# Row-by-row source fetches on the sync engine for eleven edge tiles, and the edges' bias added by VectorE

## The chip, the cores and the metric

One NeuronCore of a Trainium2 chip runs the whole kernel. The metric is the device time of one execution in microseconds (us), lower is better; of several runs the median counts.

## The reference, cut to what matters

100,000 nodes have 256 features each, and 25,000 edges, sorted by destination, connect them.

```python
def _L0_gnn_ref(feat, W1, W2, b, src, dst):
    out_deg = jnp.maximum(segment_sum(ones, src, num_segments=n), 1.0)
    in_cnt = segment_sum(ones, dst, num_segments=n)
    t1 = feat @ W1
    msg = t1[src] + feat[src] * feat[dst] @ W2
    scale = jnp.sqrt(out_deg[src]) * jnp.sqrt(out_deg[dst])
    agg = segment_sum(msg / scale[:, None], dst, num_segments=n)
    embed = jnp.where(in_cnt[:, None] > 0, t1 + agg, jnp.zeros_like(t1)) + b
    embed = leaky_relu(embed, negative_slope=0.01)
    return embed / jnp.maximum(norm(embed, axis=1), 1e-12)
x = _layernorm(x + _L0_gnn_ref(x, W1, W2, b, src, dst), axis=-1)
```

A node without an incoming edge gets a constant row added before its layer norm. Only nodes that are the destination of an edge need their sources, the two products with W1 and W2, the bias and the unit length.

## The kernel before, in words

**Dense part.** All rows of `x` go through 98 chunks of 128 x 8 rows, as if no node had an edge. In `dense_step(c)` SyncE (SP) loads chunk c + 3 into one of 7 slots of `xy`, after the slot's store has landed; VectorE (DVE) adds the constant row (L707) and takes the row statistics (L764); ScalarE (ACT) applies them (L478) and issues the store (L494). The first steps also count out-degrees with TensorE (PE) matmuls of one-hots, and ACT writes their roots to a table in HBM.

**Edge part.** The edges lie in 197 tiles of up to 127 new edges (partition 0 carries the sum from the tile before), two tiles a pair, 99 pairs. Per tile GpSimd (POOL) issues five indirect DMAs of 128 indices each: the sources' rows into `xs` (L397, `gather_sources`), the destinations' rows into `xd` (L408, `gather_dests`), two look-ups of degree roots (L416, `look_up`), and at the end the scatter of finished rows to `out` (L427, `scatter`). `xs` holds 20 pairs, `xd` 34. A source gather of pair p waits on `s_sums` until TensorE has used the pair that held its buffer, p - 20.

Per pair, TensorE forms the carried sum of each tile (L912), the sums of sources over equal destinations (L923), turns the destinations (L936), and multiplies with W1 and W2 (`products`, 16 matmuls of L951 into a PSUM bank `ps_e[q]`). Ahead of these 16, one bf16 matmul of three rows of ones and the bias in three bf16 parts (L945) puts the bias into the bank. DVE builds the match matrix (L793, `match_keys`) from a row of keys `kr` that SP loads three pairs ahead (L313, `load_keys`, which waits for the match three pairs before); it adds and multiplies sums and turned rows (L804, L805, `combine`), applies the leaky slope (L846) and adds the scaled row (L865). ACT copies the bank to `z` (L550, `copy_emb`), copies the carried row into `xs` (L537, `carry`), squares (L560), and normalizes (L579, `edge_norm`), which raises `s_done` for the scatter.

**Order.** Each engine walks the same list `order`: dense steps, with the first 12 pairs put between dense steps 34 to 89, one every fifth step, then pairs 12 to 98. Work of pair q is spread over steps: SP issues the keys of q + 3 in step q, PE multiplies pair q - 3, DVE combines q - 2 and applies the slope to q - 5, ACT copies q - 4, normalizes q - 9. POOL has its own list: all first gathers, 394 look-ups (with ten pairs of source gathers between), a wait for the last stores of the dense part, and then per pair p two scatters, two source gathers of p + 28, two destination gathers of p + 32.

Of the kernel before, what the change touches and what calls it, by code (L numbers as in the profile page):

```python
# [19 lines left out]
def gnn_resnorm(nc, x, src, dst, w1, w2, b, out):  # L20
# [6 lines left out]
    ALU = mybir.AluOpType  # L27
    ACT = mybir.ActivationFunctionType
    P = 128
# [62 lines left out]
    LAST = 9  # L92

    def batch(k):
        return range(HT * k, min(HT * (k + 1), USED))
# [20 lines left out]
    with ctx:  # L116
# [13 lines left out]
        w_sb = sb("w_sb", [P, 2, KB, D])  # L130
        eps = sb("eps", [P, 1])
        ones3 = sb("ones3", [3, P], BF16)
        bias3 = sb("bias3", [3, 2, D], BF16)
# [33 lines left out]
        with ExitStack() as shared:  # L167
            iota_i = sb("iota_i", [P, LO + HC], I32, stack=shared)
            bb = sb("bb", [P, D], stack=shared)
            csq = sb("csq", [P, D], stack=shared)  # L170
            cst = sb("cst", [P, D], stack=shared)
            cn = sb("cn", [P, 4], stack=shared)
            split_f = sb("split_f", [1, 2, D], stack=shared)
            split_h = sb("split_h", [1, 3, D], BF16, stack=shared)
            rows_i = sb("rows_i", [P, 3, 2, P], I32, stack=shared)
            rows_f = sb("rows_f", [P, 3, 2, P], stack=shared)
            rows_k = sb("rows_k", [P, 2, P], stack=shared)
            cols_i = sb("cols_i", [P, 2, TILES], I32, stack=shared)
            hilo_i = sb("hilo_i", [P, 2, 2, TILES], I32, stack=shared)
            same = sb("same", [P, TILES], stack=shared)  # L180
# [72 lines left out]

        s_xsin = sems("s_xsin", 8)
        s_xdin = sems("s_xdin", 8)
        s_kr = sems("s_kr", NK)
# [6 lines left out]
        s_ab = sem("s_ab")  # L263
        s_emb = sem("s_emb")
        s_z = sem("s_z")
        s_leaky = sem("s_leaky")
# [24 lines left out]
        def sources_in(t):  # L291

            return s_xsin[t % 8], 16 * (min(t, USED - 1 - (USED - 1 - t) % 8) // 8 + 1)

# [6 lines left out]
        def _(sp):  # L301
# [26 lines left out]
            for k in range(3):  # L328
                sp.dma_start(rows_i[0:FULL, k, 1, :], shifted_rows(k, TOP + 1, FULL, P)).then_inc(s_rows, 16)
            sp.dma_start(bb[:, :], b.rearrange("(o d) -> o d", o=1).to_broadcast([P, D])).then_inc(s_bias, 16)  # L330
            sp.wait_ge(s_pads, 3)
# [17 lines left out]
            sp.dma_start(keys[0:P].rearrange("(t e) -> t e", e=P), rows_k[REST - 1:REST, 1, :]).then_inc(s_keys, 16)  # L349

            def dense_step(c):
                if is_chunk(c + AHEAD):
                    load(c + AHEAD)

            def pair_step(q):
                if is_pair(q + NK):
                    load_keys(q + NK)

            for kind, n in order:
# [17 lines left out]
        def _(pool):  # L377
# [11 lines left out]
            def gather_sources(p):  # L389
                if p >= XP:  # L390
                    pool.wait_ge(s_sums, p - XP + 1)
                for t in (2 * p, 2 * p + 1):
                    if t >= 8:
                        pool.wait_ge(s_xsin[t % 8], 16 * (t // 8))
                    if t >= USED:
                        continue
                    nc.gpsimd.indirect_dma_start(  # L397
                        xs[:, t % KX, :], None, x, bass.IndirectOffsetOnAxis(ap=rix[:, t, 0:1], axis=0)).then_inc(s_xsin[t % 8], 16)
# [67 lines left out]
        def _(act):  # L466
# [79 lines left out]
            def copy_emb(q):  # L546
                act.wait_ge(s_emb, q + 1)
                if q >= NZ:
# [69 lines left out]
        def _(dve):  # L618
# [7 lines left out]
            for k, pad in enumerate((PAD_SRC, PAD_DST, PAD_DST + 1)):  # L626
                nc.vector.memset(rows_i[FULL:P, k, 1, :], pad).then_inc(s_pads, 1)
            nc.vector.memset(look[:, USED:TILES, :], 1.0)
            dve.wait_ge(s_bias, 16)
            setup(nc.vector.tensor_copy(split_h[:, 0, :], bb[0:1, :]))  # L630
            nc.vector.scalar_tensor_tensor(out=cst[:, :], in0=bb[:, :], scalar=SLOPE, in1=bb[:, :],
                                           op0=ALU.mult, op1=ALU.max).then_inc(s_leakyb, 1)
            setup(nc.vector.tensor_tensor(split_f[:, 0, :], bb[0:1, :], split_h[:, 0, :], ALU.subtract))
            setup(nc.vector.tensor_copy(split_h[:, 1, :], split_f[:, 0, :]))
# [173 lines left out]
            def pair_step(q):  # L808
# [34 lines left out]
                if is_pair(q - 5):  # L843
# [3 lines left out]
                                                   in1=z[:, m % NZ, :, :].rearrange("p h d -> p (h d)"), op0=ALU.mult,  # L847
                                                   op1=ALU.max).then_inc(s_leaky, 1)
                if is_pair(q - 2):
                    combine(q - 2)  # L850
# [38 lines left out]
        def _(pe):  # L889
# [49 lines left out]
            def products(q):  # L939
# [3 lines left out]
                if q == first_on_cst:  # L943
                    pe.wait_ge(s_added, STEPS)
                nc.tensor.matmul(ps_e[q][:, :], ones3[:, :], bias3[:, :, :].rearrange("p h d -> p (h d)"),  # L945
                                 start=True, stop=False)
                for h in range(2):
                    acc = ps_e[q][:, h * D:(h + 1) * D]
                    for m in range(2):
                        for k in range(KB):  # L950
                            last = nc.tensor.matmul(acc, ab[:, q % NA, m, h, k, :], w_sb[:, m, k, :],  # L951
                                                    start=False, stop=(h == 1 and m == 1 and k == KB - 1))
                last.then_inc(s_emb, 1)
# [46 lines left out]
```

## Time and profile before

| what | value |
|---|---|
| median of 3 runs | 1270.57 us (1269.39 to 1272.21) |
| the profiled execution | 1268.3 us |
| its span | 1266.5 us |
| busy over the span | PE 60%, DVE 81%, ACT 68%, POOL 75% |
| granted TensorE clock, mean | 0.80 of full |

The span runs from the first to the last instruction that the profiler recorded. A busy share is a mean over the dense part (to about 646 us) and the pairs after it. Register, branch, semaphore and DMA-issuing instructions don't count as busy, so SP has no share of its own: its work is seen as DMA issues ("SPq"), and its waits in a list of its own. POOL's share counts the issue of an indirect DMA, but not the fixed pause behind each.

### The profile page before, as it was taken

Reading aid. Unit: us, or ns where it says so; the run is one execution under the profiler, and the core shown is the slowest. Engines: PE = TensorE matmul, PEld = TensorE weight load, DVE = VectorE, ACT = ScalarE, POOL = GpSimd, SP = SyncE. Lnnn points to the kernel's source line nnn. Section 1 sums busy time; section 2 is a strip of 40 time slices with the busy share of each in tenths; the row PEclk is TensorE's granted clock in tenths of the full one; section 3 lists DMA queues with packets and bytes.
Section 4 is the critical chain, followed back from the end, with each engine's and each line's share of the span. In section 5 each row is a group of like instructions: output and inputs, shape, how many; then the busy total and the mean of one; then the engine's idle time right before and its main releaser. Section 6 shows DMA issues by size and latency. Waiting matters only on the chain.

```text
span 1266.5 us, 16375 instructions
## 1 busy us (share of the span) xinstructions
PE 762.5 (60%) x3665; PEld 515.7 (41%) x3665; DVE 1030.2 (81%) x3336; ACT 866.7 (68%) x2192; POOL 953.5 (75%) x995
## 2 busy tenths in 40 slices
PE   3875000021123333333059999999999999999980
PEld 1442000010012222222036767666767766776760
DVE  6998999999999999999956666667666667666671
ACT  3797888878878877788875555655555665555561
POOL 7777777777777777777777777777777777777775
PEclk9897555555566666666669999999999999999995
DMA  8576999999999999999943333333433443333321
GB/s 292 176 280 239 354 416 410 387 403 379 383 393 377 384 361 365 367 354 342 338 143 96 103 109 113 113 116 117 117 117 118 120 122 120 119 119 118 109 94 68
DMA packets 87513, 292.91 MB, mean 231 GB/s; under 512 B 29265, under 2 KB 43962, under 8 KB 62584
## 3 DMA queue, kind: packets, MB, share of 16 engines
q1 hardware_dynamic: 32072, 116.46, 26.2%
q10 hardware_dynamic: 14368, 102.81, 19.5%
q0 software_dynamic: 40976, 72.60, 18.9%
q8 instruction: 30, 0.49, 0.2%
q14 instruction: 67, 0.55, 0.1%
HBM read 168.19 MB, written 128.72 MB: 234 GB/s over the span
## 4 chain that ended last, share of the span: by engine, by line
DVE 45%; PE 40%; DMA 5%; issue 3%; ACT 3%; POOL 3%; ACTq 0%; SPq 0%; POOLq 0%; DVEq 0%
PE ps L951 22%; DVE bst L764 16%; DVE xy L707 16%; PE ps L923 7%; PE ps L912 6%; DMA out_dram<-xd,six 4%; DVE oh_lo L685 3%; PE ps L936 3%; ACT xy L478 2%; PE ps L945 2%; POOL out_dram L427 2%; DVE oh_hi L683 1%; DVE var L754 1%; POOL xs L397 1%; DVE rstd L773 1%
## 5 line engine op out<-in xcount | busy, mean ns | idle before, releaser
L416 POOL DMA_INDIRECT look<-degree_root_table,tix x394 | 372.3, 945 | 120.1 <-issue 120.1
L478 ACT ACTIVATE xy<-xy,nmr,rstd 128x256 f32<-128x256 f32 (+1 forms) x783 | 404.3, 587 | 35.2 <-DVE nmr L728 25.3
L951 PE MATMUL ps<-w_sb,ab 128*128 128x256 f32 x1584 | 392.6, 404 | 0.0
L912 PE MATMUL ps<-xs,match 128*1 128x256 f32 x394 | 123.8, 397 | 415.8 <-ACT xs L537 262.3
L951 PEld LDWEIGHTS ps<-w_sb,ab 128*128 128x128 f32 x1584 | 310.1, 201 | 67.2 <-issue 24.6
L764 DVE BATCH_NORM_STATS2 bst<-xy 128x6 f32<-128x256 f32 (+1 forms) x783 | 282.8, 402 | 0.0
L427 POOL DMA_INDIRECT out_dram<-xd,six x197 | 197.8, 1004 | 60.1 <-issue 51.9
L397 POOL DMA_INDIRECT xs<-in_x_dram,rix x197 | 193.9, 984 | 60.5 <-issue 57.3
L707 DVE TENSOR_TENSOR xy<-xy,ps 128x2048 f32<-128x2048 f32 x98 | 222.5, 2270 | 0.0
L408 POOL DMA_INDIRECT xd<-in_x_dram,rix x182 | 173.3, 952 | 55.5 <-issue 55.5
L912 PEld LDWEIGHTS ps<-xs,match 128*1 128x1 f32 x394 | 17.3, 81 | 468.2 <-issue 467.5
L550 ACT ACTIVATE z<-ps 128x512 f32<-128x512 f32 x99 | 59.1, 597 | 188.1 <-PE ps L951 184.0
L819 DVE TENSOR_SCALAR nrc<-nrm 128x2 f32<-128x2 f32 x99 | 20.4, 206 | 140.4 <-ACT nrm L567 140.4
L923 PE MATMUL ps<-match,xs 128*128 128x128 f32 x792 | 117.3, 292 | 0.0
L923 PEld LDWEIGHTS ps<-match,xs 128*128 128x128 f32 x792 | 98.4, 195 | 44.1 <-issue 44.1
L537 ACT ACTIVATE xs<-ps 1x256 f32<-1x256 f32 x197 | 73.0, 371 | 57.8 <-PE ps L912 56.3
L804 DVE TENSOR_TENSOR ab<-ps,xdt 128x512 f32<-128x512 f32 x99 | 68.3, 690 | 49.4 <-PE ps L951 49.4
L579 ACT ACTIVATE xd<-xd,enm,ers 128x256 f32<-128x256 f32 x198 | 106.3, 584 | 0.0
L903 PE MATMUL ps<-oh_hi,oh_lo 128*128 128x392 f16 x394 | 75.3, 354 | 29.2 <-ACT oh_hi L505 17.0
L865 DVE SCALAR_TENSOR_TENSOR xd<-ps,unit,xd 128x256 f32<-128x256 f32 x198 | 83.5, 463 | 0.0
L560 ACT ACTIVATE sq<-ps 128x256 f32<-128x256 f32 x198 | 73.5, 371 | 7.0 <-DVE ps L846 3.8
L505 ACT ACTIVATE oh_hi<-iota_h,step_at 128x392 f16<-128x392 f16 x118 | 62.5, 608 | 16.2 <-DVE step_at L669 7.8
(84 smaller groups left out, 923.8 us busy)
## 6 DMA issues: line engine op xcount, KB each, us to landing
xy<-in_x_dram SPq DMA_DIRECT2D x97, 1024.0 KB, 9.3
out_dram<-xy ACTq DMA_DIRECT2D x97, 1024.0 KB, 9.0
kr<-edge_keys SPq DMA_DIRECT2D x99, 128.0 KB, 3.1
look<-degree_root_table,tix POOLq DMA_INDIRECT x394, 6.2
xs<-in_x_dram,rix POOLq DMA_INDIRECT x197, 3.0
out_dram<-xd,six POOLq DMA_INDIRECT x197, 2.4
xd<-in_x_dram,rix POOLq DMA_INDIRECT x182, 3.2
xy<-in_x_dram SPq DMA_DIRECT2D x1, 672.0 KB, 8.3
```

The costliest lines, as they stand in the source:

```text
L397: nc.gpsimd.indirect_dma_start(xs[:, t % KX, :], None, x, bass.IndirectOffsetOnAxis(ap=rix[:, t, 0:1], axis=0)).then_inc(s_xsin[t % 8], 16)
L408: nc.gpsimd.indirect_dma_start(xd[:, t % KD, :], None, x, bass.IndirectOffsetOnAxis(ap=rix[:, t, 1:2], axis=0)).then_inc(s_xdin[t % 8], 16)
L416: nc.gpsimd.indirect_dma_start(look[:, t, k:k + 1], None, table, bass.IndirectOffsetOnAxis(ap=tix[:, t, k:k + 1], axis=0)).then_inc(s_look ...
L427: nc.gpsimd.indirect_dma_start(out, bass.IndirectOffsetOnAxis(ap=six[:, t, 0:1], axis=0), xd[:, t % KD, :], None, bounds_check=last_row, o ...
L478: ins = nc.scalar.activation(xy[0:pc, slot, r, :], xy[0:pc, slot, r, :], ACT.Identity, scale=rstd[0:pc, slot, r:r + 1], bias=nmr[0:pc, slo ...
L579: ins = nc.scalar.activation(xd[:, t, :], xd[:, t, :], ACT.Identity, scale=ers[:, q % NS, h:h + 1], bias=enm[:, q % NS, h:h + 1])
L707: nc.vector.tensor_tensor(rows, rows, ps_cst[0:pc, :, :].to_broadcast([pc, rc, D]), ALU.add).then_inc(s_added, 1)
L764: ins = nc.vector.bn_stats(bst[0:pc, c % 2, r, :], xy[0:pc, slot, r, :])
L865: last = nc.vector.scalar_tensor_tensor(out=xd[:, t, :], in0=ps_e[m][:, h * D:(h + 1) * D], scalar=unit[:, m % NS, h:h + 1], in1=xd[:, t, ...
L912: nc.tensor.matmul(ps_c, match[:, t // 2 % NM, t % 2, 0:1], xs[:, t % KX, :], start=True, stop=True).then_inc(s_csum, 1)
L923: last = nc.tensor.matmul(ps_s[q % 2][:, at:at + P], xs[:, t % KX, k * P:(k + 1) * P], match[:, q % NM, h, :], start=True, stop=True)
L951: last = nc.tensor.matmul(acc, ab[:, q % NA, m, h, k, :], w_sb[:, m, k, :], start=False, stop=(h == 1 and m == 1 and k == KB - 1))
```

## The change

SP fetches the source rows of tiles 28, 30, 32 and 34 in dense steps 12 and on, 8 rows a step, and those of tiles 58, 80, 102, 124, 146, 168 and 190 in the pair steps from 12 on, 12 rows a step, one tile in 11 steps. It loads the node numbers in groups of up to 32 from `src` in HBM into registers, and issues one DMA of 1 KB a row with a register as its address. POOL issues no source gather for these eleven tiles. For pairs 12 to 98 TensorE's bias matmul is gone, the first of the W1 matmuls of each half starts the bank, and DVE adds the bias to the bank in place, ahead of `combine`; `copy_emb` waits for that add.

```diff
+    ROWS_DENSE = [2 * p for p in (14, 15, 16, 17)]
+    ROWS_PAIRS = [2 * p for p in range(29, 98, 11)]
+    BY_ROW = ROWS_DENSE + ROWS_PAIRS
+    FETCH_FROM, PER_DENSE, PER_PAIR, GROUP = 12, 8, 12, 32
...
+            def fetch_rows(n, tiles):
+                done = P * BY_ROW.index(tiles[0])
+                for k in range(fetched[0], min(fetched[0] + n, done + P * len(tiles))):
+                    i, e = k // P, k % P
+                    t = BY_ROW[i]
+                    if e == 0:
+                        if i >= 2:
+                            sp.wait_ge(s_xsrow[i % 2], 16 * TE * (i // 2))
+                        if t // 2 >= XP:
+                            sp.wait_ge(s_sums, t // 2 - XP + 1)
...
+                    if not rows:
+                        first = t * TE - 1 + e
+                        size = min(GROUP, P - e, 1024 - first % 1024)
+                        _, values = nc.values_load_multi_w_load_instructions(
+                            src[first:first + size].rearrange("(o e) -> o e", o=1), engines=[mybir.EngineType.SP],
...
+                        rows.extend(values)
+                    sp.dma_start(xs[e:e + 1, t % KX, :], x[bass.ds(rows.pop(0), 1), :]).then_inc(s_xsrow[i % 2], 16)
...
             def dense_step(c):
                 if is_chunk(c + AHEAD):
                     load(c + AHEAD)
+                if c >= FETCH_FROM:
+                    fetch_rows(PER_DENSE, ROWS_DENSE)
 
             def pair_step(q):
                 if is_pair(q + NK):
                     load_keys(q + NK)
+                if fetched[0] < P * len(BY_ROW):
+                    t = BY_ROW[fetched[0] // P]
+                    if t in ROWS_PAIRS and (fetched[0] % P > 0 or q >= t // 2 - XP + 3):
+                        fetch_rows(PER_PAIR, [t])
...
                 for t in (2 * p, 2 * p + 1):
-                    if t >= 8:
-                        pool.wait_ge(s_xsin[t % 8], 16 * (t // 8))
+                    if t in BY_ROW:
+                        continue
+                    if gathers_to(t - 8) > 0:
+                        pool.wait_ge(s_xsin[t % 8], 16 * gathers_to(t - 8))
...
             def copy_emb(q):
-                act.wait_ge(s_emb, q + 1)
+                if q < pairs_in:
+                    act.wait_ge(s_emb, q + 1)
+                else:
+                    act.wait_ge(s_biased, q - pairs_in + 1)
...
+                if is_pair(q - 4) and q - 4 >= pairs_in:
+                    m = q - 4
+                    dve.wait_ge(s_emb, m + 1)
+                    both = ps_e[m][:, :].rearrange("p (h d) -> p h d", h=2)
+                    nc.vector.tensor_tensor(both, both, bb[:, :, :].to_broadcast([P, 2, D]), ALU.add).then_inc(s_biased, 1)
                 if is_pair(q - 2):
                     combine(q - 2)
...
-                nc.tensor.matmul(ps_e[q][:, :], ones3[:, :], bias3[:, :, :].rearrange("p h d -> p (h d)"),
-                                 start=True, stop=False)
+                if q < pairs_in:
+                    nc.tensor.matmul(ps_e[q][:, :], ones3[:, :], bias3[:, :, :].rearrange("p h d -> p (h d)"),
+                                     start=True, stop=False)
...
                             last = nc.tensor.matmul(acc, ab[:, q % NA, m, h, k, :], w_sb[:, m, k, :],
-                                                    start=False, stop=(h == 1 and m == 1 and k == KB - 1))
+                                                    start=(q >= pairs_in and m == 0 and k == 0),
+                                                    stop=(m == 1 and k == KB - 1 and (h == 1 or q >= pairs_in)))
```

The bias tile `bb` moves out of the shared region of SBUF, so that it lives to the end. Pair p stands for tiles 2p and 2p + 1.

## Rows read from the trace of the kernel before

**Rows 1.** Windows: us, each engine's busy time (count), granted clock, DMA share, GB/s.

```profile
150.00:180.00 30.00, 0.00 (x0) 0.00 (x0) 30.00 (x86) 24.80 (x52) 22.68 (x25) 0.50 1.02 416
...
240.00:270.00 30.00, 0.00 (x0) 0.00 (x0) 30.00 (x86) 24.72 (x52) 22.68 (x25) 0.50 1.01 385
...
850.00:950.00 100.00, 100.00 (x507) 69.81 (x506) 68.32 (x238) 58.59 (x184) 76.31 (x78) 1.00 0.40 118
```

**Rows 2.** Costliest groups, two of POOL: busy, mean ns of one, idle before.

```profile
L416 POOL DMA_INDIRECT look<-degree_root_table,tix x394 | 372.3, 945 | 120.1 <-issue 120.1
...
L397 POOL DMA_INDIRECT xs<-in_x_dram,rix x197 | 193.9, 984 | 60.5 <-issue 57.3
```

**Rows 3.** Timeline of POOL at its turn to scatters, and at its end.

```profile
660.93 1.02 POOL L427 DMA_INDIRECT out_dram<-xd,six  x1 [0.30 <-issue]
...
1184.26 0.99 POOL L397 DMA_INDIRECT xs<-in_x_dram,rix  x1 [0.31 <-issue]
...
1250.05 0.98 POOL L427 DMA_INDIRECT out_dram<-xd,six  x1 [0.30 <-issue]
...
1255.20 0.98 POOL L427 DMA_INDIRECT out_dram<-xd,six  x1 [0.30 <-issue]
```

**Rows 4.** Timeline of ACT, the normalizing of pairs 96, 97 and 98.

```profile
1238.12 1.08 ACT L579 ACTIVATE xd<-xd,enm,ers 128x256 f32<-128x256 f32 x2
...
1239.29 2.06 ACT L579 ACTIVATE xd<-xd,enm,ers 128x256 f32<-128x256 f32 x4
```

**Rows 5.** The last store of the dense part, and the stores' times to landing.

```profile
646.47 0.34 ACTq L494 DMA_DIRECT2D out_dram<-xy  x1
...
DMA to landing us min/median/max: 4.1/9.0/12.4
```

**Rows 6.** DMA issues of the keys: count, KB each, us to landing.

```profile
kr<-edge_keys SPq DMA_DIRECT2D x99, 128.0 KB, 3.1
```

**Rows 7.** Timeline of PE, first use of pair 98's sources.

```profile
1210.30 0.59 PE L912 MATMUL ps<-xs,match 128*1 128x256 f32 x2
```

**Rows 8.** The chain of waits, one pair of TensorE: start, us, what.

```profile
1134.81 3.65 PE ps L951 x16
...
1141.03 0.32 PE ps L945
1141.35 3.65 PE ps L951 x16
```

**Rows 9.** Timeline of ACT and DVE at the start of one pair step.

```profile
903.14 0.60 ACT L550 ACTIVATE z<-ps 128x512 f32<-128x512 f32 x1 [2.04 <-PE ps L951]
903.24 0.69 DVE L804 TENSOR_TENSOR ab<-ps,xdt 128x512 f32<-128x512 f32 x1 [0.53 <-PE ps L951]
...
905.71 0.37 ACT L537 ACTIVATE xs<-ps 1x256 f32<-1x256 f32 x1 [0.63 <-PE ps L912]
```

**Rows 10.** Waits of SP's DMA queue: us in total, times, longest.

```profile
SPq L313 <- DVE match L793: 537.0, 85, 21.0
SPq L307 <- DMA out_dram<-xy: 528.2, 89, 43.5
```

**Rows 11.** Timeline of SP's DMA issues: one-row issues, 16-piece rows, keys of 15.

```profile
7.55 0.25 SPq L334 DMA_DIRECT2D rows_i<-in_dst_dram  x1
7.84 0.25 SPq L335 DMA_DIRECT2D rows_i<-in_dst_dram  x1
...
10.80 3.79 SPq L344 DMA_DIRECT2D bias<-split_h  x6
...
620.33 31.96 SPq L313 DMA_DIRECT2D kr<-edge_keys  x3
```

**Rows 12.** The chain of waits, start of VectorE's add in two dense steps.

```profile
154.54 2.20 DVE xy L707
159.82 2.20 DVE xy L707
```

**Rows 13.** DMA queue of SP, 700 to 1150 us: packets, MB, share of 16 engines.

```profile
q1 hardware_dynamic: 9936, 9.05, 7.9%
```

More of the change, by code:

```diff
@@ L131, in gnn_resnorm @@
         eps = sb("eps", [P, 1])
+        bb = sb("bb", [P, 1, D])
         ones3 = sb("ones3", [3, P], BF16)
@@ L168, in gnn_resnorm @@
             iota_i = sb("iota_i", [P, LO + HC], I32, stack=shared)
-            bb = sb("bb", [P, D], stack=shared)
             csq = sb("csq", [P, D], stack=shared)
@@ L254, in gnn_resnorm @@
         s_xsin = sems("s_xsin", 8)
+        s_xsrow = sems("s_xsrow", 2)
         s_xdin = sems("s_xdin", 8)
@@ L264, in gnn_resnorm @@
         s_emb = sem("s_emb")
+        s_biased = sem("s_biased")
         s_z = sem("s_z")
@@ L291, in sources_in, with gathers_to @@
         def sources_in(t):
-            return s_xsin[t % 8], 16 * (min(t, USED - 1 - (USED - 1 - t) % 8) // 8 + 1)
+            if t in BY_ROW:
+                i = BY_ROW.index(t)
+                return s_xsrow[i % 2], 16 * TE * (i // 2 + 1)
+            return s_xsin[t % 8], 16 * gathers_to(t)
+        def gathers_to(t):
+            return sum(1 for k in range(t % 8, t + 1, 8) if k < USED and k not in BY_ROW)
         def dests_in(t):
@@ L329, in _ @@
                 sp.dma_start(rows_i[0:FULL, k, 1, :], shifted_rows(k, TOP + 1, FULL, P)).then_inc(s_rows, 16)
-            sp.dma_start(bb[:, :], b.rearrange("(o d) -> o d", o=1).to_broadcast([P, D])).then_inc(s_bias, 16)
+            sp.dma_start(bb[:, 0, :], b.rearrange("(o d) -> o d", o=1).to_broadcast([P, D])).then_inc(s_bias, 16)
             sp.wait_ge(s_pads, 3)
@@ L349, in _ @@
             sp.dma_start(keys[0:P].rearrange("(t e) -> t e", e=P), rows_k[REST - 1:REST, 1, :]).then_inc(s_keys, 16)
+            fetched = [0]
+            rows = []
+            def fetch_rows(n, tiles):
[8 more added lines that the diff above has]
+                            sp.wait_ge(s_sums, t // 2 - XP + 1)
+                        fetched[0] = k + 1
+                        continue
[4 more added lines that the diff above has]
+                            src[first:first + size].rearrange("(o e) -> o e", o=1), engines=[mybir.EngineType.SP],
+                            min_val=0, max_val=N - 1,
+                            skip_runtime_bounds_check_because="every source is a node of the graph, 0 to N - 1")
+                        rows.extend(values)
+                    sp.dma_start(xs[e:e + 1, t % KX, :], x[bass.ds(rows.pop(0), 1), :]).then_inc(s_xsrow[i % 2], 16)
+                    fetched[0] = k + 1
             def dense_step(c):
@@ L392, in gather_sources @@
                 for t in (2 * p, 2 * p + 1):
-                    if t >= 8:
-                        pool.wait_ge(s_xsin[t % 8], 16 * (t // 8))
+                    if t in BY_ROW:
+                        continue
+                    if gathers_to(t - 8) > 0:
+                        pool.wait_ge(s_xsin[t % 8], 16 * gathers_to(t - 8))
                     if t >= USED:
@@ L629, in _ @@
             dve.wait_ge(s_bias, 16)
-            setup(nc.vector.tensor_copy(split_h[:, 0, :], bb[0:1, :]))
-            nc.vector.scalar_tensor_tensor(out=cst[:, :], in0=bb[:, :], scalar=SLOPE, in1=bb[:, :],
+            setup(nc.vector.tensor_copy(split_h[:, 0, :], bb[0:1, 0, :]))
+            nc.vector.scalar_tensor_tensor(out=cst[:, :], in0=bb[:, 0, :], scalar=SLOPE, in1=bb[:, 0, :],
                                            op0=ALU.mult, op1=ALU.max).then_inc(s_leakyb, 1)
-            setup(nc.vector.tensor_tensor(split_f[:, 0, :], bb[0:1, :], split_h[:, 0, :], ALU.subtract))
+            setup(nc.vector.tensor_tensor(split_f[:, 0, :], bb[0:1, 0, :], split_h[:, 0, :], ALU.subtract))
             setup(nc.vector.tensor_copy(split_h[:, 1, :], split_f[:, 0, :]))
```

## The prediction

> **What bounds the kernel now.** I read the windows first. In the dense part VectorE is busy in all 30 of 30 us and the DMA engines' share is full; in the pairs TensorE is busy in 100 of 100 us, VectorE in 68 and ScalarE in 59 [rows 1]. So TensorE looks like the bound after 646 us. POOL's share of 76% misleads. Its costliest groups show a fixed pause of 0.3 us behind each issue: a look-up costs (372.3 + 120.1) / 394 = 1.25 us, a source gather (193.9 + 60.5) / 197 = 1.29 us [rows 2]. 76.3 us busy in 78 issues is thus a full queue, and it is full in the dense windows too: 25 issues of 1.25 us are 31 us. The timeline agrees: the turn from look-ups to scatters at 660.93 has only the usual 0.30 us before it, the last scatter starts at 1255.20, and the span ends 11.3 us later [rows 3]. POOL sets the end.
>
> TensorE is a close second. Pair 96 is normalized at 1238.12 + 1.08 = 1239.20 [rows 4] and its scatter starts at 1250.05 [rows 3]: 10.85 us of margin. A faster POOL alone would gain 10.85 us and then wait for ScalarE. Both parts of the change are needed for more.
>
> **POOL's part.** Eleven gathers go. Four stood ahead of the look-ups (1.25 us each, the price near there), seven lie among look-ups and pairs (1.29 us): 4 x 1.25 + 7 x 1.29 = 14.0 us [rows 2]. What comes next on this queue? The wait for the dense part's last store: issued at 646.47, it lands 4.1 to 9.0 us later, 650.6 to 655.5 [rows 5], and POOL would arrive at 660.93 - 5.0 = 655.9. Covered, with little to spare. The gather of pair 98 moves from 1184.26 [rows 3] to 1170.3 and lands some 3.1 us after, as the keys do [rows 6], at 1173.4; TensorE asks for it at 1210.30 [rows 7] less what it gains below, 26.6: 1183.7. Covered by 10 us.
>
> **TensorE's and VectorE's part.** A pair takes 1141.35 - 1134.81 = 6.54 us on TensorE, of which the bias matmul is 0.32 [rows 8]. 87 of 99 go. Pair 98's first use comes 83 x 0.32 = 26.6 us earlier, pair 96's normalizing 85 x 0.32 = 27 us. POOL needs only 14.0 - 10.85 = 3.2 us of it, so the rest is spare and not time. VectorE's new add has the shape of L804, 0.69 us, and stands where VectorE has waited 0.53 us for the same matmuls [rows 9]; with 4.45 + 0.69 of 6.22 us it stays under TensorE. The copy to z, which started at 903.14, now starts behind the add, at 903.24 + 0.69 + some 0.1 = 904.0: 0.9 us later [rows 9]. Queued behind it on ScalarE is the copy of the carried row, for which TensorE's second carried product waits; the second copy stands at 905.71 after 0.63 us idle [rows 9]. Most of the 0.9 us falls into that idle time. I take 6.2 to 6.35 us a pair, and the cost as nothing while it stays under the limit found below.
>
> **SP's part.** 11 x 127 = 1,397 row DMAs: 508 in 64 dense steps, 889 in 77 pair steps. SP has the time: of the span it sits 537 us before key loads and 528 us before chunk loads [rows 10]. One row costs an issue, address arithmetic, and its share of a register load. Issue: one-row DMAs from HBM follow each other at 0.29 us (7.55, 7.84) with 0.04 us between; rows that went out as 16 pieces took 3.79 / 6 = 0.63 us [rows 11]. The rows here come from HBM too: I take 0.29. Arithmetic: nothing in the trace; I take about one gap, 0.05 us, between nothing and the 0.29 us of an issue. Register load: none in the trace. From below nothing; from above one round trip to HBM a register, 3.1 us [rows 6], which would be 2,750 us for the pair tiles alone and is not credible beside loads of 32 at a time. One trip for a group of 32 is 3.1 / 32 = 0.10 us a row. Together 0.44 us.
>
> A pair step then holds SP for 12 x 0.44 + 0.3 = 5.6 us of 6.22, a dense step for 8 x 0.44 + 0.3 = 3.8 us of 159.82 - 154.54 = 5.28 us [rows 12]. No chunk or key load is late; the chunk loads queued behind the rows start after a store landed, once a step. What if it is dearer? SP is free from 620.33, when it has issued the keys of 15 [rows 11]. To the end of the fetches: 620.3 + 77 x 0.3 + 889 r, for r us a row. Then keys landing 3.1, match 1, six pairs at 6.22, 1241.35 - 1210.30 = 31.1 from pair 98's first use to its normalizing, 11.3 of tail: the span is 727 + 889 r if SP sets it [rows 3, 4, 6, 7]. At 0.44 that is 1118, hidden. It meets the forecast at r = 0.59 and the kernel before at r = 0.607. The Trainium skill (Runtime: NRT & Kernel Launch, Instruction fetch mechanics) puts a register load at about 200 ns a register even in bulk, an estimate of 0.29 + 0.05 + 0.20 = 0.54 us a row; the sum would be the same, but with only 0.05 us left to the point where SP decides.
>
> **Sum.** 1266.5 - 14.0 = 1252.5 us of span; the profiled execution of 1268.3 becomes 1254.3, and the median, 2.3 us above it, 1256.6.
>
> **Rivals.**
>
> *A, slower: SP sets the pace.* Per row 0.607 us is the point. For it: 12 rows a step nearly fill the step already at 0.44, two of three terms are not in the trace, and rows may go out as 16 pieces at 0.63. Keys then come late, VectorE's match waits, TensorE after it, and POOL's scatters for ScalarE. At 0.63: span 727 + 560 = 1287, median 1291. At 0.73, the pieces and the load of 0.10: 1380. Against it: the one-row issues from HBM at 0.29 [rows 11].
>
> *B: the pair loop.* The add sits between TensorE, ScalarE's z, the carried row and TensorE again. If the loop takes the 0.32 us back, a pair stays at 6.54, pair 96 is ready at 1239.2 where POOL wants it at 1236.0: 3.2 us are lost, 1260. Slower only past 6.54 + 10.85 / 84 = 6.67 us. The whole 0.9 us on top would be 1301. Against it: ScalarE's idle 0.63 us and VectorE's 0.53 us a pair [rows 9].
>
> *C: the dense part slips.* The DMA engines move 416 GB/s at best and 385 a little later, at a share above 1 [rows 1]: headroom of 7%, 0.39 us of a 5.28 us step. A packet of the keys' queue, rows of 1 KB too, takes 0.079 x 16 x 450 / 9936 = 0.057 us [rows 13]. Eight rows are 0.46 us if they all fall on one engine, or in pieces on every engine; 0.07 too much, over 64 steps 4.5 us, and POOL's wait covers 655.9 - 650.6 = 5.3 of it. At double the price it slips 34 us, and the end is 15 us later than before. A mild case, 10 us of slip, gives 1261. The Trainium skill (DMA: Bandwidth & Descriptors, Why a DMA increments its semaphore by 16 and not by 1) says that a copy whose slowest dimension gives one piece runs on one engine, always the lowest-numbered; by this rule one engine would carry all the extra and every chunk load would wait for its share on it.
>
> *D: it does nothing,* since POOL's issues stretch beside SP's: each is 1.25 to 1.29 us in stages of very different traffic [rows 1, 2], so I give it little.
>
> **Chances.** Forecast 0.58; A 0.25 (slower 0.22, same 0.02, a part of the gain 0.01); B 0.08 (0.06 faster, 0.01 same, 0.01 slower); C 0.06 (0.04, 0.01, 0.01); D 0.03. Faster by over 0.2%, about what a measurement of this kernel can tell from no change, 0.69; within it 0.07; slower 0.24. The lower end is the sum less the spread of the runs shown: 1253. No case but A's and a bad B goes far up; 1300 takes in A at 0.64 us a row and leaves out little over one in ten. The likeliest case's own range is 1253 to 1259.
>
> **What would show it.** Right: POOL's queue still has no wait but the 0.3 us, 186 source gathers for 197, last scatter near 1241; L945 in 12 copies; a pair at 6.2 to 6.35 us on TensorE; normalizing of pair 96 near 1212 to 1222; SP's waits before key loads well above zero. Wrong: POOL waits for ScalarE or for a store; the time from a key load to its match falls from three steps to its landing; row issues at over 0.55 us; VectorE idle before the add of a dense step (L707), waiting for a load.

## The result, and the profile after

| kernel | median, us | runs | profiled execution | its span |
|---|---|---|---|---|
| before | 1271.39 (1269.39 to 1272.50) | 4 | 1268.3 | 1266.5 |
| after | 1530.16 (1518.30 to 1535.32) | 4 | 1535.32 | 1533.5 |

The changed kernel takes 1.2024 times as long, with a 95% interval of 1.1948 to 1.2100: 259 us slower. The forecast was a gain of 14 us, and the range ended at 1300.

The chain of waits of after, its shares by engine and by line (L386 loads the registers, L391 issues the rows):

```profile
SPq 56%; issue 20%; DVE 12%; POOL 4%; ACT 3%; DMA 3%; PE 2%; ACTq 0%; POOLq 0%; DVEq 0%
SPq L386 28%; SPq L391 24%; POOL out_dram L478 3%; DVE xy L761 3%; DVE bst L818 3%; DVE oh_lo L739 2%; SPq L322 2%; SPq L328 2%; ACT xy L529 2%; DMA out_dram<-xy 1%; DVE oh_hi L737 1%; PE ps L1012 1%; DMA xy<-in_x_dram 1%; DMA kr<-edge_keys
```

More than half of the chain runs through SP, an engine that had no row among the busy ones before. The windows that answer to [rows 1]:

```profile
150.00:180.00 30.00, 0.00 (x0) 0.00 (x0) 24.09 (x71) 19.68 (x42) 22.71 (x24) 0.50 0.91 345
240.00:270.00 30.00, 0.00 (x0) 0.00 (x0) 25.01 (x70) 20.40 (x42) 22.70 (x24) 0.50 0.85 318
...
960.00:1060.00 100.00, 70.07 (x320) 49.45 (x320) 50.00 (x165) 36.69 (x120) 58.97 (x61) 0.83 0.30 88
```

VectorE is no longer full in the dense part, and the DMA engines move 318 GB/s where they moved 385. In the pairs TensorE is busy in 70 of 100 us and its granted clock is 0.83, where it was busy without a gap at 1.00. POOL's timeline, beside [rows 3]:

```profile
664.50 0.95 POOL L467 DMA_INDIRECT look<-degree_root_table,tix  x1 [0.30 <-issue]
...
761.14 1.02 POOL L478 DMA_INDIRECT out_dram<-xd,six  x1 [95.70 <-ACT xd L633]
...
1522.07 0.99 POOL L478 DMA_INDIRECT out_dram<-xd,six  x1 [0.30 <-issue]
```

The first scatter is 100 us late (660.93 before), the last 267 us (1255.20). So the loss falls into the dense part first and into the pairs after it. Two of the waits of after, and SP's own waits, beside [rows 10]:

```profile
POOL out_dram L478 <- ACT xd L633: 279.4, 44, 95.7
...
DVE match L847 <- DMA kr<-edge_keys: 164.2, 23, 10.8
...
DVE xy L761 <- DMA xy<-in_x_dram: 108.1, 21, 12.1
```

```profile
SPq L322 <- DMA out_dram<-xy: 199.9, 24, 43.0
...
SPq L328 <- DVE match L847: 25.7, 5, 7.5
```

SP's waits before key loads, 537.0 us before, are down to 25.7, and VectorE waits for keys and for chunks instead. SP's issues show why (first the pairs, then the dense part; L328 are keys, L322 chunks):

```profile
756.02 0.35 SPq L328 DMA_DIRECT2D kr<-edge_keys  x1
756.56 6.02 SPq L391 DMA_DIRECT2D xs<-in_x_dram  x12
762.62 0.35 SPq L328 DMA_DIRECT2D kr<-edge_keys  x1
763.16 18.81 SPq L391 DMA_DIRECT2D xs<-in_x_dram  x12
...
782.57 4.79 SPq L391 DMA_DIRECT2D xs<-in_x_dram  x12
```

```profile
178.03 3.10 SPq L391 DMA_DIRECT2D xs<-in_x_dram  x8
181.17 0.36 SPq L322 DMA_DIRECT2D xy<-in_x_dram  x1
181.71 11.62 SPq L391 DMA_DIRECT2D xs<-in_x_dram  x8
193.38 0.73 SPq L322 DMA_DIRECT2D xy<-in_x_dram  x1
```

Twelve rows without a register load among them take 4.79 us, of a step of 6.22; with one they take 18.81. Eight take 3.10 us of a dense step of 5.28, or 11.62. The loads themselves, all instructions of L386: duration in ns as min/median/max, first and last start.

```profile
L386 SPq TENSOR_LOAD <-in_src_dram_ptr x45: 992/1182/4671, 154.0 to 1405.4; - x45
...
L386 SPq TENSOR_LOAD <-in_src_dram x45: 2007/12297/15422, 158.5 to 1406.6; - x45
```

Each group costs two loads, one of the tensor's address and one of its up to 32 node numbers. The second has two prices, as the chain of after shows (3.42 and 12.98 us for 32 numbers each, 1.23 for the address):

```profile
903.55 3.42 SPq L386
...
932.70 1.23 SPq L386
934.04 12.98 SPq L386
```

The groups of 32 split by where they begin. Tile t's numbers start at byte 508t of `src`. In tiles 80, 124 and 168 that is a multiple of 16, and such a group takes 3.3 to 3.9 us (0.11 us a register); in tiles 58, 102, 146 and 190 it is 8 bytes off, and one takes 12.6 to 13.7 us (0.40). In the dense part it is 3.7 to 6.0 us in tiles 28 and 32, and 12.6 to 15.4 in 30 and 34. Summed over the trace: in the pairs 29 groups, 251 us of numbers and 36 of addresses, 287 us for 889 rows, 0.32 us a row; in the dense part 16 groups, 194 us for 508 rows, 0.38 us a row.

Both parts then add up. Dense: 508 rows at a pitch of 0.41 us, 194 us of loads, and 64 chunk issues with their gaps at 0.55 are 437 us of SP's queue in 64 steps of 5.28 us, 338 us: 99 us over. Pairs: 889 x 0.41 + 287 + 77 x 0.53 for the keys and their gaps = 692 us, and from SP's key load at 732.6, behind the last chunk, to its last row at 1432.3 it is 700.

### The profile page after: what moved, and what is told of

Read it like the earlier page. It is cut to its first block, busy times and chain, and to the rows that moved or that the text cites. A ratio compares the mean times of both kernels' runs of the same rounds, so it can differ in the third digit from the quotient of the medians.

```text
span 1533.5 us, 20612 instructions
## 1 busy us (share of the span) xinstructions
PE 769.7 (50%) x3578; PEld 528.8 (34%) x3578; DVE 1082.5 (71%) x3423; ACT 859.2 (56%) x2192; POOL 944.5 (62%) x984
## 3 DMA queue, kind: packets, MB, share of 16 engines
q0 software_dynamic: 40448, 71.16, 15.6%
## 4 chain that ended last, share of the span: by engine, by line
SPq 56%; issue 20%; DVE 12%; POOL 4%; ACT 3%; DMA 3%; PE 2%; ACTq 0%; POOLq 0%; DVEq 0%
SPq L386 28%; SPq L391 24%; POOL out_dram L478 3%; DVE xy L761 3%; DVE bst L818 3%; DVE oh_lo L739 2%; SPq L322 2%; SPq L328 2%; ACT xy L529 2%; DMA out_dram<-xy 1%; DVE oh_hi L737 1%; PE ps L1012 1%; DMA xy<-in_x_dram 1%; DMA kr<-edge_keys 0%; ACT xd L633 0%
## 5 line engine op out<-in xcount | busy, mean ns | idle before, releaser
L971 PE MATMUL ps<-xs,match 128*1 128x256 f32 x394 | 131.0, 417 | 680.5 <-ACT xs L588 499.5
L1012 PE MATMUL ps<-w_sb,ab 128*128 128x256 f32 x1584 | 420.9, 425 | 0.0
L478 POOL DMA_INDIRECT out_dram<-xd,six x197 | 197.9, 1005 | 328.9 <-ACT xd L633 279.4
L1012 PEld LDWEIGHTS ps<-w_sb,ab 128*128 128x128 f32 x1584 | 331.2, 215 | 99.2 <-issue 29.8
L761 DVE TENSOR_TENSOR xy<-xy,ps 128x2048 f32<-128x2048 f32 x98 | 223.1, 2276 | 108.1 <-DMA xy<-in_x_dram 108.1
L448 POOL DMA_INDIRECT xs<-in_x_dram,rix x186 | 183.0, 984 | 67.5 <-issue 55.2
L847 DVE TENSOR_SCALAR match<-kr,cols,weight 128x128 f32<-128x128 f32 x198 | 60.6, 360 | 165.2 <-DMA kr<-edge_keys 164.2
L538 ACT ACTIVATE std<-var,eps 128x8 f32<-128x8 f32 x98 | 29.2, 298 | 169.1 <-DVE var L808 169.1
L907 DVE TENSOR_TENSOR ps<-ps,bb 128x512 f32<-128x512 f32 x87 | 60.5, 695 | 35.9 <-PE ps L1012 31.7
```

What stands on the lines that cost most here:

```text
L448: nc.gpsimd.indirect_dma_start(xs[:, t % KX, :], None, x, bass.IndirectOffsetOnAxis(ap=rix[:, t, 0:1], axis=0)).then_inc(s_xsin[t % 8], 16)
L478: nc.gpsimd.indirect_dma_start(out, bass.IndirectOffsetOnAxis(ap=six[:, t, 0:1], axis=0), xd[:, t % KD, :], None, bounds_check=last_row, o ...
L761: nc.vector.tensor_tensor(rows, rows, ps_cst[0:pc, :, :].to_broadcast([pc, rc, D]), ALU.add).then_inc(s_added, 1)
L971: nc.tensor.matmul(ps_c, match[:, t // 2 % NM, t % 2, 0:1], xs[:, t % KX, :], start=True, stop=True).then_inc(s_csum, 1)
```

## Experiments

The kernel before was timed beside each on the same chip, with medians of 1269.0 to 1270.8 us, and a gain or loss below is against the one beside it. "Last add" is the start of VectorE's last add of the dense part, 633.0 in the kernel before; "first scatter" answers to its 660.93.

**One register load (one_load).** All rows fetch the nodes of the first group, so most sources are other rows than the reference's.

```diff
-            rows = []
+            rows, kept = [], []
...
+                    if not rows and kept:
+                        rows.extend(kept)
                     if not rows:
...
                         rows.extend(values)
+                        kept.extend(values)
```

> The changed kernel, but SP loads node numbers into registers once (the first group of 31) and uses these for all 1,397 row fetches: the other 44 register loads are left out, and the eleven tiles' sources are other rows of x, fetched in the same way. Theory L (the register loads fill SP: 287 us of them in the pairs, 194 us in the dense part): a pair step holds SP for 12 x 0.41 + 0.4 = 5.3 us, under TensorE's 6.2, and a dense step for 3.7 of 5.3 us, so the first forecast comes back: 1256 to 1264 us. Rival R (the row fetches themselves, their issues or their landing on one DMA engine, set the pace): hardly changed, over 1450 us. Rival B (VectorE's add in the pair loop): over 1400 us.

1283.80 us, ratio 1.0101 [1.0084, 1.0119]. All 1,397 rows are issued and only 14.0 us are lost, where 1256 to 1264 us was expected. In the pairs nothing is lost: 587.4 us from first to last scatter, where it was 594.3 before. SP's waits for VectorE's match are back:

```profile
SPq L322 <- DMA out_dram<-xy: 371.0, 78, 43.1
SPq L328 <- DVE match L850: 210.3, 84, 14.6
```

But the last add stands at 666.5, 33.5 us late, and the first scatter at 684.9: the row fetches still delay the dense part. This edit takes more than the loads from SP. A row that uses a register again needs one register instruction less, and such rows follow each other at 0.32 us, not 0.41, which is some 120 us over 1,365 rows: twelve take 3.77 us here (at 800.19), where they took 4.79. So this run does not price the loads alone; from_sbuf below does, with rows at 0.41.

**A later first group (aligned).**

```diff
-                        size = min(GROUP, P - e, 1024 - first % 1024)
+                        size = min(GROUP - first % 4, P - e, 1024 - first % 1024)
```

> The changed kernel, but a tile's first group is cut (to 2 node numbers where needed), so that every register load starts at a multiple of 16 bytes of src. In the changed kernel tiles 30, 34, 58, 102, 146 and 190 start 8 bytes off and their groups of 32 took 12 to 15 us, the others 3.4 to 5.4 us. Theory A (the start address decides): all groups of 32 take about 3.4 us in the pairs and 5.3 us in the dense part, loads fall from 481 to some 260 us, the kernel to 1270 to 1300 us. Rival (something that alternates by tile, such as the semaphore or what the tile stands beside): groups keep 12 to 13 us in the same tiles, time within 2% of 1530 us.

1371.39 us, ratio 1.0783 [1.0751, 1.0816], well above the expected 1270 to 1300. The edit cuts the first group of a tile that starts 8 bytes off by two, to 30 registers and not to 2 as the expectation has it, and so puts the later ones on multiples of 16 bytes. Six dear first groups stay, 80 us of the 311 us of loads, where 260 was expected. That makes the same tile its own control: the first group still takes 12.1 to 16.1 us, the next ones of 32 3.4 to 4.0. In the issues of tile 58 the gap between the first two lines holds the first group (13.3 us), and the 9.37 us hold a later one (3.35 us) with its address:

```profile
677.43 0.44 SPq L328 DMA_DIRECT2D kr<-edge_keys  x1
694.07 5.66 SPq L391 DMA_DIRECT2D xs<-in_x_dram  x11
...
709.65 9.37 SPq L391 DMA_DIRECT2D xs<-in_x_dram  x12
```

Tile and traffic are the same and the length nearly so (30 and 32). The start of the group makes the price.

**The bias alone (bias_only).** `ROWS_DENSE = []` and `ROWS_PAIRS = []`.

> Only the second part: VectorE adds the bias for pairs 12 to 98, POOL gathers all tiles. Theory P (POOL sets the end of the kernel before): 1268 to 1273 us, no change, with a pair of TensorE at 6.2 to 6.35 us and more than 30 us of margin before the last scatters. Rival T (TensorE sets the pace of the pairs and POOL follows): 1243 to 1250 us. Rival B (the add costs more in the loop than the matmul gave): over 1275 us.

1269.65 us, ratio 0.9996 [0.9987, 1.0006]: no difference. TensorE's pair, in the chain, is 907.78 - 901.56 = 6.22 us, and the copy to `z` starts at 905.98, 0.73 us after the start of the add:

```profile
901.56 3.65 PE ps L1012 x16
...
907.78 3.65 PE ps L1012 x16
```

```profile
905.25 0.70 DVE L907 TENSOR_TENSOR ps<-ps,bb 128x512 f32<-128x512 f32 x1
```

Pair 96 is normalized at 1224.5, and its scatter leaves at 1251.4 (1250.05 before): POOL sets the end, and what TensorE gains becomes margin. Pair 98's first use is 15.6 us earlier (1194.73), less than the 26.6 forecast; 7.4 us of the difference are eight waits of TensorE for the copy of a carried row. Those copies had themselves waited 11.2 us, in ten waits, for POOL's source gathers to land: TensorE had caught up with POOL. In left_out, with fewer gathers, neither wait is there.

**The gathers left out (left_out).** Eleven source gathers are not issued and nothing is fetched in their place; those tiles multiply what the buffers held before. They are other tiles than those of the change, all of them among the pairs.

```diff
-    ROWS_DENSE = [2 * p for p in (14, 15, 16, 17)]
-    ROWS_PAIRS = [2 * p for p in range(29, 98, 11)]
+    ROWS_DENSE = []
+    ROWS_PAIRS = [2 * p for p in range(24, 95, 7)]
...
-                i = BY_ROW.index(t)
-                return s_xsrow[i % 2], 16 * TE * (i // 2 + 1)
+                return sources_in(t - 1)
```

and the call of `fetch_rows` in `pair_step` goes.

> Bias by VectorE, and eleven source gathers of tiles among the pairs (48, 62, ... 188) left out, fetched by nobody: those tiles use what their buffer held. This is the gain that the forecast wanted, without any cost on SP. Theory P: 11 x 1.30 = 14.2 us less than before, 1255 to 1258 us. If POOL is not what sets the end: within 3 us of the kernel with the bias part alone.

1255.13 us, ratio 0.9883 [0.9867, 0.9900]: 14.65 us gained. The last scatter of this run:

```profile
1243.31 0.98 POOL L473 DMA_INDIRECT out_dram<-xd,six  x1 [0.30 <-issue]
```

**The same with TensorE's bias matmul (left_out_matmul).** As left_out, and the bias part of the change undone.

> Eleven source gathers among the pairs left out (fetched by nobody), and the bias matmul kept on TensorE as in the kernel before. The prediction's step: POOL alone gains 10.85 us of its 14 and then waits for ScalarE: 1259 to 1261 us, against 1255 with the bias on VectorE. If the bias part brings nothing: 1255 us as well.

1258.43 us, ratio 0.9917 [0.9901, 0.9934]. The span is 1256.1, 10.4 us less than before's; POOL's waits list, beside its usual pauses, this:

```profile
POOL out_dram L473 <- ACT xd L625: 6.5, 11, 1.7
```

This is the end of the margin of 10.85 us. The bias part is worth 3.3 us beside a faster POOL (the intervals of the two ratios just part), and nothing alone.

**The pair tiles alone (pairs_only).** `ROWS_DENSE = []`.

> The changed kernel without the four tiles of the dense part (POOL gathers those). Theory L: loads of 287 us in the pairs stay, 727 + 889 x 0.41 + 287 = 1378 us of span if SP sets the end, less some for where the sum is too long: 1355 to 1385 us; first scatter back near 662 us. The dense part's share of the loss is then 150 to 175 us of 260. If the loss came only from the dense part: 1262 us.

1426.93 us, ratio 1.1235 [1.1218, 1.1252], 156 us lost and above what was expected. The last add stands at 631.8, so all of it falls into the pairs.

**The dense tiles alone (dense_only).** `ROWS_PAIRS = []`.

> The changed kernel with only the four tiles of the dense part fetched by SP. Theory: the dense part ends about 95 to 105 us late as in the changed kernel, POOL's scatters start late by this, and the pairs run at 6.22 us with nothing to hold them: TensorE ends late by the same, POOL is then bound by its own queue: 1345 to 1370 us. With the pairs' share of 90 to 110 us this makes up the 260 us.

1371.47 us, ratio 1.0808 [1.0760, 1.0856], 102 us lost, just above what was expected. The last add is at 742.8, 110 us late. 156 + 102 = 258 of the 259 us: the two parts fail separately, and add.

**Pair tiles with one load (pairs_one_load).** The edits of pairs_only and one_load together; other rows as sources.

> As pairs_only, but with a single register load whose 31 numbers serve all rows (the sources of the seven tiles are other rows of x). Theory: the row fetches alone fit beside the pairs, 12 x 0.41 + 0.4 = 5.3 us of 6.22: 1259 to 1263 us. If 889 DMAs of one row hurt by themselves (SP or a DMA engine): over 1268 us.

1260.87 us, ratio 0.9925 [0.9910, 0.9940]. 889 row issues in the pairs, at 0.32 us a row as in one_load, are hidden. The kernel is 9.9 us faster than before, where seven gathers fewer on POOL are 7 x 1.29 = 9.0 us.

**Pair tiles with cheap starts (pairs_aligned).** `ROWS_DENSE = []`, and a group now ends at the next multiple of 16 bytes:

```diff
-                        size = min(GROUP, P - e, 1024 - first % 1024)
+                        size = min(-first % 4 or GROUP, P - e, 1024 - first % 1024)
```

> VectorE adds the bias, and SP fetches only the seven tiles of the pairs; the first group of tiles 58, 102, 146 and 190 is 2 node numbers, so that all further groups start at a multiple of 16 bytes. Theory A (an aligned group of 32 costs about 3.5 us and 1.1 us for its pointer, an unaligned one 13 and 1.1): loads about 140 us in the pairs; the sum of the prediction with what the rows cost now, 727 + 889 x 0.41 + 140 = 1232 us of span if SP set the end, which is under POOL's 1267.8 - 7 x 1.3 - 1 = 1258: so 1259 to 1263 us, faster than before by 0.6 to 0.8%. If the start address is not what decides: as the run with unaligned groups, over 1350 us.

1290.96 us, ratio 1.0159 [1.0145, 1.0173], where 1259 to 1263 was expected. The loads fell from 288 us in pairs_only to 147 (105 of numbers, 41 of addresses), and the time by 136 us of the 156 lost, but SP still decides:

```profile
DVE match L847 <- DMA kr<-edge_keys: 50.6, 19, 4.1
```

Here r = 0.41 + 147 / 889 = 0.575 us a row, and the prediction's sum, 727 + 889 r, gives 1238; the span is 1288.6. The 50 us that it lacks can be read off this trace:

```profile
1186.68 3.10 SPq L391 DMA_DIRECT2D xs<-in_x_dram  x8
1189.83 25.83 SPq L328 DMA_DIRECT2D kr<-edge_keys  x7
```

The last row is out at 1189.8, and the span ends 99 us later, not 83.6: 15 us. A key issue with its gaps takes 0.53 us, not 0.3, which is 18 us over 77 steps. Of the rest, some 17 us, SP's waits for the match between 620.33 and the last row are half, 8.6 us in seven: SP cannot run ahead of VectorE by more than three pairs, so it was not wholly free for rows from 620.33 on. The other half is small gaps around the loads and rows. With these the sum is 777 + 889 r, an estimate fitted to this one run; for pairs_only, at 0.41 + 288 / 889 = 0.734, it gives 1430 where the span is 1423.6.

**Node numbers from SBUF (from_sbuf).** The numbers are loaded to SBUF once, and the registers from there, in all eleven tiles.

```diff
+            sp.dma_start(srow[:, 0, :], shifted_rows(0, 1, TOP, P)).then_inc(s_srow, 16)
+            sp.dma_start(srow[0:FULL, 1, :], shifted_rows(0, TOP + 1, FULL, P)).then_inc(s_srow, 16)
...
-                        size = min(GROUP, P - e, 1024 - first % 1024)
+                        size = min(GROUP - e % 4, P - e)
...
-                            src[first:first + size].rearrange("(o e) -> o e", o=1), engines=[mybir.EngineType.SP],
+                            srow[at:at + 1, half, e:e + size], engines=[mybir.EngineType.SP],
```

> The changed kernel with all eleven tiles, but SP loads its registers from a copy of the source rows in SBUF (two more loads at the start, 1 KB a partition) instead of from src in HBM, in groups that start at a multiple of 16 bytes after the first. If an SBUF load is as dear as an aligned one from HBM, 0.11 us a register and no pointer: loads 155 us in all, 1300 to 1330 us, the dense part late by 40 to 60 us. If it is cheaper than 0.05 us: close to the run with a single load, 1284 us. If dearer than 0.3 us: over 1450 us.

1284.42 us, ratio 1.0098 [1.0083, 1.0113]: the time of one_load, with the right rows and at 0.41 us a row. The loads take 178 us in all, where after has 481, and 246 of the 259 us are gone with the rows' pitch and number unchanged. So the loads are the cause of these. The expectation tied the time to the load's price, and that failed: the loads are dearer than the 155 us of its first case, and the time is that of its second. In the dense part 508 x 0.41 + 79 + 35 = 322 us fit into the 338, so there the loads no longer count.

```profile
L393 SPq TENSOR_LOAD <-srow x44: 2053/2478/11428, 152.4 to 1156.5; - x44
```

No address is loaded. In the pairs a group of 32 takes 2.05 to 2.6 us (0.07 us a register); the first group of a tile, 31 numbers that start 4 bytes behind a multiple of 16, takes 6.5 to 7.1 (0.22; 11.4 at 654). The start may count in SBUF too, but 31 is also the only odd length there, and the two were not parted. What is left is the dense part: last add at 665.7.

**What delays the dense part when loads are cheap?** One theory is that SP is late with the chunk loads. The other is that one DMA engine is: a row of 1 KB in one piece goes to one engine, and each chunk load waits for its share there. Four kernels keep one load for all rows (other rows as sources) and no row fetches in the pairs. half_one_piece has `ROWS_DENSE = [2 * p for p in (14, 15)]` and 4 rows a step.

> Two tiles of the dense part (28, 30) in place of four, 4 rows a dense step, a single register load, each row one piece of 1 KB; no tile of the pairs. With eight such rows a step the dense part ended 33 us late although SP was idle for part of each step. Theory E (a one-piece DMA always uses the same DMA engine, which then holds up each chunk load): half the rows, 5 to 17 us late. If SP's lateness did it: under 2 us late.

1265.98 us in one run, last add 634.6 (POOL has two gathers fewer): within 2 us of before and not the 5 to 17 us late that the theory of the one engine had. half_16_pieces splits each row's addresses in 16 pieces of 64 B.

> As half_one_piece, but each row goes out as 16 pieces of 64 bytes, which spreads it over 16 DMA engines. Issues at some 0.6 us: 4 x 0.65 + 0.4 = 3 us of a step of 5.3. Theory E: the dense part ends within 3 us of the kernel before (633 us for its last add), though SP is busier. If it is SP or the number of packets: as late as with one piece or later.

1265.79 us in one run. The trace shows the same single piece of 1 KB a row, the sixteen having been joined, so this repeats the run before and decides nothing. The next two keep all of POOL's gathers, so that POOL gains nothing, and issue 8 rows a step in one piece (eight_one_piece), or in four of 252 B (eight_four_pieces, which leaves out the last four bytes of each).

```diff
-                    sp.dma_start(xs[e:e + 1, t % KX, :], x[bass.ds(rows.pop(0), 1), :]).then_inc(s_xsrow[i % 2], 16)
+                    sp.dma_start(xs[e:e + 1, t % KX, :].rearrange("o (a b) -> o a b", a=4)[:, :, 0:63], x[bass.ds(rows.pop(0), 1), :].rearrange("o (a b) -> o a b", a=4)[:, :, 0:63]).then_inc(s_xsrow[i % 2], 16)
```

> The dense part alone, as in the changed kernel but with a single register load: rows of tiles 28, 30, 32, 34, eight a step, each one piece of 1 KB; POOL gathers the four tiles as well, SP's rows come over them; no tile of the pairs by rows. Control for the next run. Both theories: the dense part's last add near 666 us, 33 us late, as with all eleven tiles and a single load.

> As eight_one_piece, but each row in four pieces of 63 floats (every 64th column stays POOL's), so that a row's DMA can use four engines. Theory E (a one-piece DMA always uses the same DMA engine, and eight a step fill what that engine had left): the last add at 633 to 645 us, under 12 us late, with issues no cheaper. Theory S (SP's issues between the chunk loads, or the number of DMAs or packets, hold up the loads): 660 us or later.

1290.01 us in one run, last add 664.3; and 1342.66 us in one run, last add 717.2. By the times alone SP looks like the cause, but four pieces changed its price too: an issue takes 0.577 us instead of 0.228 and the rows follow each other at 0.67 us instead of 0.32, so eight and a chunk are 8 x 0.67 + 0.4 = 5.8 us in a step of 5.28. That experiment was confounded. The semaphore events of the trace tell the cases apart. A chunk load raises its semaphore in 16 increments. The table has medians, over the loads issued between 170 and 480 us: from the issue to three of the increments, and how long after the landing of the store that it waits for the load is issued.

| kernel | last, us | 15th | 8th | last less 15th | issued behind the store |
|---|---|---|---|---|---|
| before | 9.4 | 8.8 | 7.1 | 0.44 | 0.02 |
| half_one_piece | 10.7 | 9.4 | 7.3 | 1.34 | 0.02 |
| eight_one_piece | 15.7 | 7.8 | 6.5 | 7.73 | 0.02 |
| one_load | 15.8 | 7.7 | 5.9 | 8.16 | 0.02 |
| from_sbuf | 14.1 | 8.4 | 6.9 | 4.17 | 0.8 |
| eight_four_pieces | 6.9 | 6.5 | 5.5 | 0.15 | 17.7 |
| dense_only | 7.7 | 7.2 | 6.3 | 0.22 | 11.2 (after: 11.4) |

With eight rows of one piece, SP issues each chunk in time, 15 of 16 increments are early, and one comes 8 us behind them. With four pieces, or with register loads from HBM, none lags, and SP itself is late. So the dense part has two limits, and the second shows once the first is gone. That the late increment is one DMA engine's is argued from this and not shown: no run here spread the rows over more engines at an unchanged price on SP. The windows agree: in eight_one_piece the DMA engines' mean share falls below that of before (1.00 at 386 GB/s in this stretch), although more is asked of them.

```profile
260.00:360.00 100.00, 16.64 (x54) 9.07 (x54) 91.68 (x260) 74.36 (x158) 75.61 (x81) 0.53 0.93 349
```

**A version that beats both (best).** from_sbuf with two dense tiles (14 and 15 as pairs) at 4 rows a step, and the seven pair tiles.

```diff
-    ROWS_DENSE = [2 * p for p in (14, 15, 16, 17)]
+    ROWS_DENSE = [2 * p for p in (14, 15)]
...
-    FETCH_FROM, PER_DENSE, PER_PAIR, GROUP = 12, 8, 12, 32
+    FETCH_FROM, PER_DENSE, PER_PAIR, GROUP = 12, 4, 12, 32
```

> The version that the runs point to: bias by VectorE; registers loaded from SBUF; the seven tiles of the pairs and two of the dense part (28, 30), four rows a dense step. A pair step of SP: 889 x 0.41 + 88 of loads + keys = 6.3 us, hardly over TensorE's 6.22; the dense part under 2 us late. POOL loses nine gathers: 1270.6 - 9 x 1.3 - 1 = 1257 to 1261 us, faster than before by 0.8 to 1.1%.

1260.74 us (1259.61 to 1265.00), ratio 0.9942 [0.9929, 0.9955], 8.3 us faster than before: 0.6%, where 0.8 to 1.1% was expected.

```profile
660.37 1.02 POOL L485 DMA_INDIRECT out_dram<-xd,six  x1 [1.86 <-ACT xd L640]
```

POOL now waits at its turn to scatters: the last add is at 641.8, 8.7 us late where under 2 was expected, and the cover is used up.

## Why the prediction was wrong

**POOL's part held.** 14.0 us were forecast; left_out, whose eleven gathers at 1.29 us are 14.2, gives 14.65. That POOL sets the end, with 10.85 us of margin before ScalarE, held too: 10.4 us of span in left_out_matmul.

**The bias part held in what it is worth**, and its mechanism: 6.22 us a pair, no time alone, 3.3 us beside POOL's gain (3.2 forecast; with intervals of some 2 us on each run, so close a match is partly luck). Rival B did not come. What TensorE gains was put too high, 26.6 us against 15.6 in bias_only. The cover of its sources was tested for pair 98 alone, and TensorE caught up with POOL's gathers some pairs before it. In left_out, where sources come earlier, pair 96 is normalized at 1215.8, 23 us before [rows 4].

**The step that failed is SP's part, and in it the term of the register load.** The prediction took 0.10 us a row, as one trip of 3.1 us for a group of 32. The runs showed 0.32 us a row in the pairs and 0.38 in the dense part. Issue and arithmetic, 0.34 forecast, were 0.41. Together 0.73 us a row in the pairs, where the prediction had 0.44 and its own limit at 0.59 to 0.61. This is rival A's case, by way of the load and not of the pieces; its 1380 at 0.73 was the price for pairs alone, and pairs_only took 1427. The upper bound from the rows, 3.1 us a register, had been set aside as not credible, and between it and 0.10 the trace held nothing; that was a reason to take the register load as open, not to choose the low end.

The Trainium skill (Runtime: NRT & Kernel Launch, Instruction fetch mechanics) has about 200 ns a register for loads in bulk. This case's traces have 0.11 us at a start on 16 bytes and 0.40 at 8 bytes off in the pairs, and 0.07 from SBUF at the better start. Over the pairs of after, the loads of numbers come to 251 / 889 = 0.28 us a register. The Trainium skill's figure was much nearer than the 0.10 that was taken.

**The formula of the limit failed as well.** It was 50 us short: a key issue at 0.3 us for 0.53 (18 us), a tail of 83.6 us for 99 (15), and the rest in gaps and in waits, since "SP is free from 620.33" left out that each key load waits for a match three pairs back (8.6 us in pairs_aligned). With 777 + 889 r the kernel before is met at (1266.5 - 777) / 889 = 0.55 us a row, and the forecast at (1252.5 - 777) / 889 = 0.535. The estimate from the Trainium skill's figure, 0.54, would have stood on that line, not 0.05 under it. With 0.44 the pairs would still have been hidden, as those of from_sbuf are (0.41 + 100 / 889 = 0.52), so that the load is the cause and the formula a second error.

**The dense part.** The step was costed as a mean, 3.8 us of 5.28. It is 437 / 64 = 6.8 us, and it comes in bursts, 3.1 us three times and then 11.6, with the chunk load queued behind. That is 102 of the 259 us, and no rival had it: A was priced for the pairs alone. Rival C, which had a chance of 0.06, is the second limit. Its severe case, 34 us of slip and an end 15 us later than before, is near what one_load shows, 33.5 and 14.0 us. Of this the Trainium skill (DMA: Bandwidth & Descriptors, Why a DMA increments its semaphore by 16 and not by 1) says that a copy of one piece runs on one engine, always the lowest-numbered; the 16th increment that lags by 7.7 us agrees with the one engine, and which one it is the trace does not name.

**What it says of the chances.** Two of the three terms of SP's row had no row in the trace, and the forecast had 0.58 and A 0.25. A was named, but its range ended at 0.64 us a row, inside the bounds. Its signs came: POOL waits for ScalarE (279.4 us), the match for keys (164.2) and VectorE for chunks (108.1); only the dear row issue did not, as the price was in the loads.

**Left open.** Why a group that starts 8 bytes off costs almost four times as much was not tried beyond the start itself, nor were starts 4 or 12 bytes off in HBM. In SBUF start and odd length were not parted, and the one DMA engine behind the late increment is argued, not shown. Why best gains 8.3 us where nine gathers are 11.5 is only partly accounted for, by the 1.86 us wait.

## What to carry to other kernels

An idle engine is a place for work only if each instruction of the moved work has a price from a trace; where one has none, measure that one alone, above all a load that the engine must wait for, because everything queued behind it waits too. Cost a queue in its worst step and not only in its mean, and ask what its own waits allow it to do ahead: here three pairs. Registers loaded from SBUF and, in the dense part, two tiles for four at half the rate turned 20% slower into 0.6% faster, with the idea unchanged.

## What the runs showed of the hardware

- A load of registers from HBM costs by the register: 0.47 us for 1, 1.8 to 2.0 for 16 and 3.3 to 4.0 for 32, in the pairs, if it starts on a multiple of 16 bytes; 0.84 to 0.99 for 2 and 12.4 to 13.7 for 32 if it starts 8 bytes off. Two odd lengths cost more than the next even one: 15 registers 2.5 to 2.7 us, 31 of them 4.1 to 4.6; 29 took 3.4 to 3.6.
- Each such load of a kernel's input has a load of its address ahead of it, mostly 1.0 to 1.3 us and up to 2.8 in the pairs of after, and up to 4.7 in its dense part; a load from SBUF has none.
- A row of 1 KB with a register as address takes 0.228 us to issue in one piece and 0.577 in four. The rows follow each other at 0.41 us in one piece; where they use a register again, at 0.32 in one piece and 0.67 in four. Sixteen pieces that adjoin on both sides were joined into one.
- Eight copies of one piece a step, 8 KB beside a load of 1 MB, put the last of the load's 16 increments 7.7 us behind the 15th (0.44 before); four of them put it 1.3 us behind.
